# Batch 1 rotated in the first attention turn, and grouped finishing of the routed tiles

## The diff under test

Three things change. First, the projection rotates, splits and stores batch 0 alone. Features of batch 1 are copied with their bias into the space of the expert weights, and the rotation, split and stores of batch 1 run in the first turn of the attention, on VectorE, with the v projection of batch 1 as well. The order of the weight loads follows, and the bias of v is added by GpSimd when v is staged. The score bound uses the norms of q and k separately. Second, from tile 7 on, VectorE takes the down product straight from PSUM, from two banks in turn; tiles 0 to 6 are still copied and finished as a backlog. Third, the roots are taken for pairs of tiles, and one by one for the last two; totals have eight buffers. The last base chunk is normalised at step 4 and not at step 3.

```diff
-Y_BUFS, OUT_BUFS = 8, 4
+SAVED = 2 * NC_Q
+OUT_BUFS = 4
-ACT_BASE, BASE_STEPS = 2, (1, 3)
-FINISH_LAG = 5
-FINISH = [[k for k in range(ROUTED)
-           if FINISH_LAG + k * (ROUTED - 1 - FINISH_LAG) // (ROUTED - 1) == i] for i in range(ROUTED)]
+ACT_BASE, BASE_STEPS = 2, (1, 4)
+DIRECT, TOTALS = 7, 8
+BACKLOG = {5: (0,), 6: (1,), 7: (2,), 8: (3,), 10: (4,), 12: (5,), 14: (6,)}
+FINISH = [list(BACKLOG.get(i, ())) + ([i] if i >= DIRECT else []) for i in range(ROUTED)]
+ORDER = [k for tiles in FINISH for k in tiles]
+GROUP_ENDS = [2, 4, 6, 8, 10, 12, 14, 16, 18, 20, 21, 22]
+GROUP_STARTS = [0] + GROUP_ENDS[:-1]
...
-    ITEMS_P = [(n, which) for n in range(CHUNKS) for which in range(2)]
+    ITEMS_P = [(n, which) for n in range(NC_Q) for which in range(2)]
...
+                def save(r):
+                    act.wait_ge(features_ready, SAVED + r + 1)
+                    for half in range(2):
+                        mm = act.activation(m.raw[:, r, half, :], ps_f[r % 2][half][:, :], ACT.Identity,
+                                            bias=b_col[:, half, r % 2:r % 2 + 1])
+                    mm.then_inc(raw_copied, 1)
...
+                for r in range(2 * NC_Q):
+                    dve.wait_ge(raw_copied, r + 1)
+                    dve.tensor_reduce(most[:, r % 2, NC_Q + r // 2:NC_Q + r // 2 + 1], m.raw[:, r, 0, :], AX.X,
+                                      ALU.max, apply_absolute_value=True).then_inc(bounded, 1)
+                bound_scores()
...
+def rotate_saved(dve, m, r, made, step, count):
+    if r:
+        dve.wait_ge(made, 2 * r)
+    i, at = SAVED + r, r // 2 * QC
+    dve.tensor_tensor(m.late_turn[:, :, :], m.raw[:, r, :, :], m.rope[:, :, at:at + QC], ALU.mult).then_inc(step, 1)
+    dve.wait_ge(step, count())
+    dve.tensor_tensor(m.late_rot[:, :], m.late_turn[:, 0, :], m.late_turn[:, 1, :], ALU.add).then_inc(step, 1)
+    dve.wait_ge(step, count())
+    dve.tensor_scalar(m.parts[:, i, 0, :].bitcast(I32), m.late_rot[:, :].bitcast(I32), HIGH_BITS, None,
+                      ALU.bitwise_and).then_inc(made, 1)
+    dve.wait_ge(made, 2 * r + 1)
+    dve.tensor_tensor(m.parts[:, i, 1, :], m.late_rot[:, :], m.parts[:, i, 0, :], ALU.subtract).then_inc(made, 1)
...
                 load_small()
+                for r in range(2 * NC_Q):
+                    for part in range(PARTS):
+                        sp.wait_ge(late_made, r * PARTS + part + 1)
+                        store_part(sp, d, m, SAVED + r, part, ctx.parts_stored[1])
+                restage(1, 0)
+                load_down()
+                load_shared()
                 load_routed(0)
-                restage(1, 0)
+                restage(1, 1)
                 load_routed(1)
-                restage(1, 1)
-                load_down()
...
+                rotate_saved(dve, m, 0, late_made, late_step, late)
+                for n in range(NC_Q):
+                    rotate_saved(dve, m, n + 1, late_made, late_step, late)
+                    dve.wait_ge(late_v_ready, n + 1)
+                    dve.tensor_copy(m.v[:, TB + n * TPC:TB + (n + 1) * TPC, :],
+                                    ps_early[:, :].rearrange("p (t c) -> p t c", t=TPC)).then_inc(late_v_copied, 1)
+                rotate_saved(dve, m, NC_Q + 1, late_made, late_step, late)
...
-                    pe.wait_ge(y_copied, i + 1)
+                    if i - 2 < DIRECT:
+                        pe.wait_ge(y_taken, max(i, 1))
+                    else:
+                        pe.wait_ge(totalled, ORDER.index(i - 2) + 1)
                     for k in range(KB):
-                        mm = pe.matmul(ps_y[:, 0, :], hT[:, par, k * P:(k + 1) * P],
+                        mm = pe.matmul(tile_y[i % 2], hT[:, par, k * P:(k + 1) * P],
...
-                for i in range(1, ROUTED):
-                    root(i)
-                    give_back(i - 1)
-                give_back(ROUTED - 1)
+                for g in range(len(GROUP_ENDS)):
+                    if g:
+                        root(g)
+                    for n in range(GROUP_STARTS[g], GROUP_ENDS[g]):
+                        give_back(n)
```

More of the change, by code:

```diff
@@ L56, with normal_order @@
 EARLY = NC_Q
-Y_BUFS, OUT_BUFS = 8, 4
+SAVED = 2 * NC_Q
+OUT_BUFS = 4
 X_PORTIONS, SUM_PORTIONS = (0, 2, 8, 15, 22), (0, 4, 12, 22)
-ACT_BASE, BASE_STEPS = 2, (1, 3)
-FINISH_LAG = 5
-FINISH = [[k for k in range(ROUTED)
-           if FINISH_LAG + k * (ROUTED - 1 - FINISH_LAG) // (ROUTED - 1) == i] for i in range(ROUTED)]
+ACT_BASE, BASE_STEPS = 2, (1, 4)
[5 more added lines that the diff above has]
+GROUP_STARTS = [0] + GROUP_ENDS[:-1]
+def normal_order():
+    due, rooted, order = 0, 0, []
+    for n in range(ROUTED):
+        end = rooted if n >= ROUTED - 6 else min(due + 1, rooted)
+        order.append(list(range(due, end)))
+        due = end
+        if n + 1 in GROUP_ENDS:
+            rooted = n + 1
+    return order + [list(range(due, ROUTED))]
+NORMALISE = normal_order()
 UNIT = [((1, 4),), ((1, 0),), ((1, 5), (1, 7)), ((1, 1),), ((1, 2),), ((1, 3),),
@@ L157, in sb @@
             return own.enter_context(nc.sbuf_tensor(name, shape, dt))
[L159 to L163, removed]
+        first_xT, turn, rot = sb("xT", [P, NC_Q, QC]), sb("turn", [P, 2, 2, QC]), sb("rot", [P, ROT, QC])
+        xT = [first_xT[:, n, :] for n in range(NC_Q)] + [m.xT[:, n, :] for n in range(NC_Q)]
+        w_swap = sb("w_swap", [P, 2 * C])
+        b_col, head_of = sb("b_col", [P, 2, 2]), sb("head_of", [P, H])
+        most, top2, reach = sb("most", [P, 2, CHUNKS]), sb("top2", [P, 2]), sb("reach", [P, 2])
+        product, beyond = sb("product", [1, H]), sb("beyond", [1, H])
         ps_x = [pb(f"ps_x{i}", [P, QC]) for i in range(2)]
@@ L197, in load_table @@
                     chunk = slice(half * QC, (half + 1) * QC)
-                    sp.dma_start(rope[:, :, chunk], d.rope[:, :, chunk]).then_inc(tables_loaded[half], 16)
+                    sp.dma_start(m.rope[:, :, chunk], d.rope[:, :, chunk]).then_inc(tables_loaded[half], 16)
                 load_table(0)
                 load_chunk(1)
-                sp.dma_start(b_v[:, :], d.b_qkv[2 * C:3 * C].unsqueeze(0)).then_inc(bias_loaded, 16)
+                sp.dma_start(m.b_v[:, :], d.b_qkv[2 * C:3 * C].partition_broadcast(P)).then_inc(bias_loaded, 16)
                 load_table(1)
@@ L205, in _, with store_shift @@
                     load_chunk(n)
+                def store_shift(which, b):
+                    dst = d.parts[which].rearrange("(f s) t -> f s t", s=SLOTS_F)[:, MAX_SLOT, b * T:(b + 1) * T]
+                    src = m.shift_b[:, which, :].unsqueeze(1).to_broadcast([P, NC_Q, QC])
+                    sp.dma_start(dst.rearrange("f (n t) -> f n t", n=NC_Q), src).then_inc(ctx.parts_stored[b], 16)
                 for i, (n, which) in enumerate(ITEMS_P):
@@ L209, in _ @@
                         sp.wait_ge((high_ready, low_ready)[part], i + 1)
[L210 to L215, removed]
+                        store_part(sp, d, m, i, part, ctx.parts_stored[0])
                     if i < 2:
                         sp.wait_ge(consts_made, 1)
[L219 to L226, removed]
+                        store_shift(i, 0)
+                sp.wait_ge(ctx.parts_stored[0], ctx.PARTS_STORED[0])
+                stage_heads(sp, d, m, 0, GH, 0, 0, ctx.staged[0])
+                for which in range(2):
+                    store_shift(which, 1)
             @block.gpsimd
@@ L329, in _ @@
                     for which in range(2):
-                        if n >= 1:
+                        if 1 <= n <= NC_Q:
                             pe.wait_ge(turned, 2 * (n - 1) + which + 1)
+                        if n > NC_Q:
+                            pe.wait_ge(raw_copied, which + 1)
                         pe.matmul(ps_f[which][0][:, :], m.w_qkv[:, which * C:(which + 1) * C],
-                                  xT[:, n, :], start=True, stop=True)
+                                  xT[n], start=True, stop=True)
                         if n == 0:
@@ L336, in _ @@
                         pe.matmul(ps_f[which][1][:, :], w_swap[:, which * C:(which + 1) * C],
-                                  xT[:, n, :], start=True, stop=True).then_inc(features_ready, 1)
+                                  xT[n], start=True, stop=True).then_inc(features_ready, 1)
                     if n + 1 < CHUNKS:
                         transpose_x(n + 1)
-                    if n >= 1:
+                    if 1 <= n <= NC_Q:
                         make_v(n - 1)
-                make_v(CHUNKS - 1)
                 pe.wait_ge(greatest, 1)
                 pe.wait_ge(consts_made, 2)
-                pe.matmul(ps_x[0][0:1, 0:H], reach[:, 0:1], head_of[:, :], start=True, stop=True)\
-                    .then_inc(bound_ready, 1)
+                for which in range(2):
+                    mm = pe.matmul(ps_x[0][0:1, which * H:(which + 1) * H], reach[:, which:which + 1],
+                                   head_of[:, :], start=True, stop=True)
```

(122 more changed lines are left out.)

62 lines of the change are left out of this document (27 added, 35 removed).

## The computation

```python
qkv = x @ W_qkv + b_qkv
q, k, v = jnp.split(qkv, 3, axis=-1)              # then split in 16 heads
q = _rope_interleaved(q, cos, sin)
k = _rope_interleaved(k, cos, sin)
attn = jnp.einsum('bhqd,bhkd->bhqk', q, k) / math.sqrt(dk)
attn = jax.nn.softmax(attn + causal, axis=-1)
scores = jnp.einsum('bhqk,bhkd->bhqd', attn, v)
x = _layernorm(x + scores @ W_proj + b_proj)
...
probs = jax.nn.softmax(x @ Wr, axis=-1)
topk_vals, topk_idx = jax.lax.top_k(probs, TOP_K)
for j in range(NUM_EXPERTS - 1):                  # only the best class is used
    mask = (ind == j).astype(x.dtype)[..., None]
    acc = acc + _swiglu(x, Wu[j], Wg[j], Wd[j]) * mask
out = ALPHA * p * acc + _swiglu(x, Wu_s, Wg_s, Wd_s)
x = _layernorm(x + out)
```

## Where the time went without the edit

| what | us |
|---|---|
| median of three runs | 310.5 |
| the profiled execution's own time | 310.46 |
| its span in the trace | 308.4 |
| TensorE busy | 264.7 |
| ScalarE busy | 200.3 |
| GpSimd busy | 160.9 |
| VectorE busy | 130.7 |
| ScalarE's 144 exponentials, busy | 133.9 |
| heads of batch 0 asked for (start of the issue) | 29.97 |
| the verdict on the scores ends | 36.37 |
| first exponential starts | 40.67 |
| first evacuation of the attention starts, after 20.52 us in which VectorE was idle | 56.89 |
| first piece on the chain of waits behind the attention | 181.66 |

### Its profile

How to read it: one execution, slowest core, us unless ns; L and a number is a source line. 1 busy time by engine, 2 the same in 40 slices (tenths; PEclk the granted TensorE clock), 3 DMA queues, 4 the chain that set the end, 5 groups by cost and what they waited for, 6 DMA issues and landing times. The chain is left out here.

```text
span 308.4 us, 6072 instructions
## 1 busy us (share of the span) xinstructions
PE 264.7 (86%) x2176; PEld 155.3 (50%) x2176; DVE 130.7 (42%) x389; ACT 200.3 (65%) x257; POOL 160.9 (52%) x279
## 2 busy tenths in 40 slices
PE   4999258897979799999989879999989999999960
PEld 2355112332323235333323246667649999999950
DVE  0699600110202024532102028545454457887880
ACT  2011178999999999999999934521283666656610
POOL 5788521625243376546252403057778724777773
PEclk9999758999999999999999999999999999999995
DMA  5499998563939999603000000001176163010000
GB/s 141 157 369 381 300 316 323 153 225 101 285 72 231 52 225 101 139 2 133 6 2 2 0 2 0 0 32 56 51 153 186 53 178 107 21 33 23 26 8 0
DMA packets 37808, 35.82 MB, mean 116 GB/s; under 512 B 11173, under 2 KB 27432, under 8 KB 37779
## 3 DMA queue, kind: packets, MB, share of 16 engines
q1 hardware_dynamic: 36050, 32.38, 40.3%
q0 software_dynamic: 1728, 3.05, 3.0%
HBM read 20.03 MB, written 15.90 MB: 117 GB/s over the span
## 5 line engine op out<-in xcount | busy, mean ns | idle before, releaser
L759 ACT ACTIVATE p_sb<-ps_s 128x1024 f32<-128x1024 f32 x144 | 133.9, 1051 | 9.9 <-PE ps_s L686 9.3
L802 POOL TENSOR_SCALAR_AFFINE_SELECT p_sb<-p_sb 128x256 f32<-128x256 f32 x128 | 49.7, 407 | 78.3 <-ACT p_sb L759 75.8
L662 PE MATMUL ps_pv<-p_sb,v_st 128*32 128x512 f32 (+3 forms) x768 | 78.2, 502 | 0.6 <-POOL p_sb L802 0.5
L686 PE MATMUL ps_s<-qT,kT 32*128 32x512 f32 (+3 forms) x384 | 37.7, 423 | 20.3 <-ACT p_sb L759 16.5
L686 PEld LDWEIGHTS ps_s<-qT,kT 32*128 32x128 f32 x384 | 17.2, 188 | 67.7 <-ACT p_sb L759 53.8
L819 DVE COPY o_sb<-ps_pv 128x512 f32<-128x512 f32 x16 | 11.0, 690 | 67.5 <-PE ps_pv L662 67.5
L662 PEld LDWEIGHTS ps_pv<-p_sb,v_st 128*32 128x32 f32 x768 | 17.8, 109 | 25.6 <-issue 21.1
L1277 ACT ACTIVATE v<-w_ug 128x1024 f32 x22 | 23.3, 1057 | 5.8 <-issue 5.8
L1190 PE MATMUL ps_y<-w_d,ex_hT 128*128 x176 | 24.0, 279 | 1.9 <-DVE ex_y L1442 1.5
L1052 POOL DMA_INDIRECT out<-ex_normal,ex_ids_to x22 | 23.1, 1049 | 4.4 <-issue 4.4
L1232 ACT ACTIVATE ex_gate<-ps_g 128x512 f32<-128x512 f32 x16 | 9.5, 594 | 24.4 <-PE ps_g L1098 24.4
(11 more groups left out here) (163 smaller groups left out, 365.3 us busy)
## 6 DMA issues: line engine op xcount, KB each, us to landing
qT<-q_parts SPq DMA_DIRECT2D x8, 512.0 KB, 4.8
kT<-k_parts SPq DMA_DIRECT2D x8, 512.0 KB, 6.3
q_parts<-parts SPq DMA_DIRECT2D x4, 512.0 KB, 5.3
k_parts<-parts SPq DMA_DIRECT2D x4, 512.0 KB, 6.3
w_ug<-in_L_ffn_Wu SPq DMA_DIRECT2D x1, 1792.0 KB, 10.5
w_ug<-in_L_ffn_Wg SPq DMA_DIRECT2D x1, 1792.0 KB, 10.8
expert_in<-zeros SPq DMA_DIRECT2D x1, 1408.0 KB, 15.9
sums<-zeros SPq DMA_DIRECT2D x1, 1408.0 KB, 16.0
```

What stands on the lines that cost most here:

```text
L662: mm = pe.matmul(ps_pv[q % 2][h * VW:(h + 1) * VW, q0:QC], m.v_st[b][:, kt, h, :], p_sb[:, slot, h, at:at + width], start=j in CHUNK_START ...
L686: mm = pe.matmul(ps_s[i % S_BUFS][:, h % 2, at:at + width], m.kT[b][rows, kt * P:(kt + 1) * P], m.qT[b][rows, c * QC + q0:(c + 1) * QC], s ...
L759: act.activation(p_sb[:, (it * GROUPS + j) % P_SLOTS, 2 * pair:2 * pair + 2, :], ps_s[i % S_BUFS][:, :, :], ACT.Exp, scale=SCALE)\
L802: pool.affine_select(out=heads[:, :, a:a + P], in_=heads[:, :, a:a + P], compare_op=ALU.is_ge, fill=0.0, base=0, pattern=[[0, 2], [1, P]], ...
```

## Expected

Bounds: front by projection on VectorE, GpSimd and stores, then ScalarE's 144 exponentials until about 181 us, finally GpSimd's roots and stores. 310.5 - 5.0 (front) - 2.3 (tail) = 303.2 us, range 299.5 to 307.0.

## On the chip

Slower: a run takes 0.88% more time than it did.

The changed kernel took 313.45 us (median of six runs, 312.68 to 314.40) against 310.76 us of the kernel before on the same chip (309.58 to 311.26). The ratio is 1.0088, with a 95% interval of 1.0061 to 1.0114: it is slower by 0.9%, where 2.4% faster was forecast. The profiled execution took 313.37 us, with a span of 311.0 us where the kernel before had 308.4.

The account below looks back on a forecast made before the run.

Parts of the forecast that it names:

- the front: Before the attention: first scores at 34.5 us, 5.2 us earlier, of which 5 us reach the end.
- the tail: Finishing of routed tiles at the end, bound by GpSimd's roots and indirect stores: 2.3 us gained.
- The rival: Follow-up theory, expert stage: VectorE too full with backlog tiles; roots one group ahead would leave 312 to 314 us.
- The step that failed: Tail, GpSimd: two roots about 0.73 us, a pair 3.4 us, some 1.7 us per tile instead of 2.1.
- The later start: Tail: GpSimd starts later, since the last base chunk moves back a step, but then catches up.
- The product 2 us earlier: Tail, TensorE: last down product, before at 297.4 us, comes 2 us earlier without VectorE's waits for roots.
- the verdict: Front: the safety verdict, before at 36.4 us, comes at 31 us; first scores follow 3.4 us later.
- keep its pace: Attention: ScalarE's pace stays although about 15 us of VectorE's rotation moves into the first turn.
- The way to the other side: First turn: late rotation and stores hold weights, next heads or evacuations, stalling ScalarE 9 us: 312 us; slower had chance 0.06.

## Afterwards

### Why the prediction was wrong

The forecast was 303.2 us, made of 5.0 us gained in the front and 2.3 us gained in the tail. The kernel with the new front and the old expert stage took 306.9 us, so the front kept 3.7 of its 5.0 us. The new expert stage then lost 6.55 us where 2.3 were to be gained, and these 8.85 us are most of the 10.25 us by which the forecast missed.

**Main cause.** The change takes the roots of two tiles at once on GpSimd and then stores those same two tiles. The kernel before took the root of tile i and then stored tile i-1, whose normalisation VectorE had done meanwhile. With the new order each pair of tiles is a closed loop over two engines: root (0.74 us), normalisation on VectorE, first store 1.25 us after the root's end, second store, next root. VectorE, which runs in order, stands at the normalisation until the root is there, and makes the next hidden tile after it, so TensorE gets holes of up to 1.79 us, too. Taking the roots one group ahead, with nothing else altered, brought the changed kernel from 313.45 to 306.03 us. Putting the same order into the kernel before brought that from 310.61 to 325.42 us. The rival, that VectorE has too much to do because it finishes backlog tiles beside the direct ones, is refuted by the first of the two, in which VectorE does the same work and TensorE's down products wait for nothing.

**The step that failed** was "two cost about 0.73 us and a pair of tiles 3.4 us: some 1.7 us per tile; GpSimd then catches up". The price of the root was right (0.71 to 0.76 us, and 8.6 us for all instead of 12.4). What failed is the rest of the sum: the gaps of about half a microsecond per tile were taken over from a loop in which root and store belonged to different tiles. The diff had changed exactly this, from `root(i); give_back(i - 1)` to `root(g)` followed by the stores of g. In the changed kernel's trace a pair takes 0.74 + 1.25 + 1.03 + 0.30 + 0.97, 4.3 us, where the second tile is normalised in time for its store, and 4.84 us where VectorE makes a hidden tile and statistics between the two normalisations. From the root at 258.73 us to the one at 295.38 there are four pairs of each kind, 4.58 us on average: 2.29 us per tile, more than the 2.1 us of before and not the forecast 1.7. The prediction saw the sequence root, store, root, store for the last two tiles, but priced it at the old gaps; their stores start 2.84 us apart (302.40 and 305.24 us). From the last down product to the last store the changed kernel took 9.21 us, the kernel before 5.27.

**The later start.** The prediction also let GpSimd start later, since the last base chunk moves back a step. It did start late, but the trace of the changed kernel shows another reason (the first root, VectorE's first normalisation, the first store):

```profile
252.99 0.71 POOL L1159 TENSOR_TENSOR ex_tile_rstd<-ex_tile_var,half 128x2 f32<-128x2 f32 x1 [8.56 <-DVE ex_tile_var L1581]
...
255.13 0.35 DVE L1588 TENSOR_SCALAR ex_normal<-att,ex_tile_stats,ex_tile_rstd 128x128 f32<-128x128 f32 x1
...
256.39 1.05 POOL L1165 DMA_INDIRECT out<-ex_normal,ex_ids_to  x1 [2.70 <-DVE ex_normal L1588]
```

The last store of base rows was issued at 247.9 us and had landed 6.4 us later at the latest, by 254.3 us, so it was not what the first store waited for. The first root needs the statistics of two tiles, and VectorE makes a hidden tile and a third tile's statistics before it normalises. So the first store starts at 256.39 us, where with the old expert stage behind the same front it started at 254.97. Of the 4.12 us ahead at the first down product only 1.88 are left at the first store. No run separates this part.

**The product 2 us earlier.** The prediction let TensorE's last down product come earlier since VectorE would lose its waits for roots. In the kernel before these were 5.8 us:

```profile
L1464 DVE TENSOR_SCALAR ex_normal<-ex_total,ex_tile_stats,ex_tile_rstd 128x128 f32<-128x128 f32 x22 | 7.9, 359 | 5.8 <-POOL ex_tile_rstd L1047 5.8
```

They grew to 15.4 us instead. With the roots taken one group ahead they fell to 2.6 us and the 22 tiles took 56.7 us from first to last down product, where the kernel before took 60.0. So a gain was there to be had, larger than forecast; how much of it is due to the roots and how much to the reads straight from PSUM no run separates. GpSimd did catch up in that kernel: its roots at 282.72 and 288.30 us waited 1.74 and 2.35 us for statistics. The way from the last down product to the last store, 7.09 us, is still 1.8 us longer than in the kernel before. The sum, 306.03 us, can't be told from the 306.9 us of the new front with the old expert stage, as the intervals of their ratios (0.982 to 0.991 and 0.985 to 0.992) overlap. So it is not shown that the new expert stage gains anything even with the roots ahead.

**The front.** It was said that the verdict would come at 31 us, the scores at 34.5, that ScalarE would keep its pace, and that 5 us would reach the end. The verdict ended at 30.29, the scores started at 33.78, so 6.0 us were gained there. The heads were staged only just in time: the trace puts the start of the scores down to the load of the keys, but GpSimd began the same stage at 33.50 us without it, so it cost at most 0.3 us. Of the 6.0 us 4.1 were left at the first down product, and the new front with the old expert stage brought 3.7 us in the medians. ScalarE did not quite keep its pace. What was lost between shows in ScalarE's timeline of the changed kernel, whose first 12 exponentials are in three pieces:

```profile
34.68 5.89 ACT L856 ACTIVATE p_sb<-ps_s 128x1024 f32<-128x1024 f32 x6 [6.59 <-PE ps_s L772]
...
41.05 2.08 PE L827 MATMUL ps_pv<-w_qkv,xT_early 128*128 128x128 f32 x8
41.22 1.94 ACT L856 ACTIVATE p_sb<-ps_s 128x1024 f32<-128x1024 f32 x2 [0.65 <-PE ps_s L772]
...
44.70 3.77 ACT L856 ACTIVATE p_sb<-ps_s 128x1024 f32<-128x1024 f32 x4 [1.54 <-PE ps_s L772]
...
46.20 1.16 PE L827 MATMUL ps_pv<-w_qkv,xT_early 128*128 128x128 f32 x8
...
48.89 11.26 ACT L856 ACTIVATE p_sb<-ps_s 128x1024 f32<-128x1024 f32 x12 [0.42 <-PE ps_s L772]
```

And of the kernel before:

```profile
40.67 5.88 ACT L759 ACTIVATE p_sb<-ps_s 128x1024 f32<-128x1024 f32 x6 [7.32 <-PE ps_s L686]
47.33 27.94 ACT L759 ACTIVATE p_sb<-ps_s 128x1024 f32<-128x1024 f32 x30 [0.77 <-PE ps_s L686]
```

Between the sixth exponential and 50 us ScalarE waits 0.65 + 1.54 + 0.42 = 2.61 us for scores, where the kernel before waited 0.77 us once. The difference, 1.84 us, is nearly all of the 6.0 - 4.1 us that went missing. The late v projection stands in TensorE's queue before the scores; its first half took 2.08 us, and its second, five microseconds later, 1.16. Stretches of 3 us of the changed kernel show why the first half was the longer (us, then busy time of TensorE, its weight loads, VectorE, ScalarE and GpSimd with instruction counts, granted clock, DMA share, GB/s):

```profile
27.00:30.00 3.00, 0.25 (x4) 0.14 (x4) 1.49 (x7) 1.09 (x2) 0.00 (x0) 0.92 0.46 137
30.00:33.00 3.00, 0.00 (x0) 0.00 (x0) 0.26 (x2) 0.00 (x0) 0.00 (x0) 0.50 0.93 255
...
38.00:41.00 3.00, 3.00 (x20) 0.73 (x20) 2.66 (x4) 2.53 (x3) 1.18 (x3) 0.50 0.94 300
41.00:44.00 3.00, 3.00 (x20) 1.98 (x16) 0.83 (x2) 1.94 (x2) 1.44 (x4) 0.63 0.96 367
44.00:47.00 3.00, 2.83 (x35) 1.60 (x32) 2.80 (x4) 2.30 (x3) 0.00 (x0) 1.00 0.06 22
```

The granted clock was 0.50, the lower level of 1.2 GHz, after TensorE had been idle but for a few small products before the attention, and stood at 1.00, 2.4 GHz, in the last stretch. The Trainium skill ("Trainium Architecture — The Big Picture", What this means for kernel authors) says that TensorE runs at 1.2 or 2.4 GHz depending on recent activity; these stretches agree. In the kernel with the roots one group ahead, whose front is the same, the clock rose sooner (0.99 from 42 to 45 us, where the changed kernel had 0.80): the first half took 1.45 us and ScalarE's 1.54 us of waiting were 0.86. So a part of the 1.84 us is the clock, and a part the v projection itself. Moving it behind the rise was not tried.

**The way to the other side** that the prediction named was the late rotation delaying weights, heads or evacuations. It did not happen: the new front with the old expert stage was 3.7 us faster than the kernel before, and VectorE still waited 1.82 us for the first evacuation of the first turn. The loss came from the part that the prediction had booked as a gain.

### What to carry to other kernels

When two in-order engines hand work back and forth, price the loop, not the instructions: write the order of one engine's queue over two tiles, and ask of each instruction whether its input is made before the engine gets there or only after its own last instruction. Halving the number of small operations is worth little if the new order puts the other engine's answer between them; keep the requests one group ahead of the uses. Gaps read from a trace belong to the order in which they were measured, so they can't be carried over to a diff that changes it.

### What the runs showed of the hardware

An indirect store of GpSimd starts later when it has to wait. Behind a root, with its tile ready, it started 0.18 to 0.23 us after the root's end, and behind another store 0.30 us after. Where it waited for VectorE it started 0.80 us or a little more after the normalisation's end (in one pair of the changed kernel the root ran from 263.08 us for 0.74, the normalisation from 263.91 for 0.35, and the store from 265.06), while VectorE itself went on 0.09 us after the root. So of the 1.25 us hole only about 0.45 us is the normalisation and its own start. The remaining 0.8 us did not show at a root that waited for VectorE: in the kernel before a root started at 285.42 us, 0.10 us after the variance that it waited for (285.17 us, for 0.15). Of what the 0.8 us consists no run here shows.

A root of one column took 0.55 to 0.61 us, of two 0.70 to 0.76, of four 1.01 to 1.05: the interpolated 0.73 us for two held.

The Trainium skill ("Trainium Architecture — The Big Picture", What this means for kernel authors) says that the engines run in parallel and that work on one does not block work on another unless a semaphore is put between them. The traces agree: here it is the two semaphores of each pair, root taken and tile normalised, that joined two engines which were only 42% (VectorE) and 48% (GpSimd) busy over the span of the changed kernel.
